# Graph attention layer on 8 cores: where TensorE applies W in the last stage

**Profile.** The page is one execution under the profiler, slowest core; times in us unless marked ns, Lnnn a source line. Parts: engine busy times, 40 slices in busy tenths (PEclk is TensorE's granted clock), DMA queues, the critical chain, the costliest instruction groups (busy, mean ns, idle before and its releaser), DMA issues.

```text
span 199.2 us, 4693 instructions; the slowest of 8 cores (198.3 to 199.2 us)
## 1 busy us (share of the span) xinstructions
PE 193.1 (97%) x1710; PEld 171.9 (86%) x1710; DVE 166.5 (84%) x488; ACT 159.5 (80%) x366; POOL 23.7 (12%) x23
## 2 busy tenths in 40 slices
PE   8998999999999999999999999999999999999991
PEld 8997888888888888888888888888888888888871
DVE  0599989999999999999999999999999966015564
ACT  2788789898999999999999999999999800036653
POOL 1031922030300200030003000300210000000000
PEclk9999999999999999999999999999999999999998
DMA  5999999999999988986997689777550000000112
GB/s 123 213 355 328 401 298 327 314 337 329 306 280 296 336 283 270 294 303 235 308 314 263 253 290 313 266 271 247 211 211 5 0 0 3 0 0 30 53 53 79
DMA packets 7941, 43.80 MB, mean 220 GB/s; under 512 B 880, under 2 KB 1904, under 8 KB 3184
## 3 DMA queue, kind: packets, MB, share of 16 engines
q1 hardware_dynamic: 7776, 43.26, 66.3%
q10 hardware_dynamic: 144, 0.26, 0.5%
HBM read 42.47 MB, written 1.05 MB: 218 GB/s over the span
## 4 chain that ended last, share of the span: by engine, by line
PE 85%; DVE 7%; DMA 3%; issue 1%; ACT 1%; SPq 1%; DVEq 0%; ACTq 0%
PE acc L1069 28%; PE acc L1073 27%; PE acc L1071 27%; DMA x_own<-x_own_pairs 3%; DVE dot_out L718 3%; DVE arena L778 1%; PE acc L1102 1%; DVE arena L766 1%; DVE out_rows_sb L921 1%; SPq L388 1%; PE acc L1111 1%; PE acc L1114 1%; PE acc L1118 1%; DVE stats L678 0%; DVE x_plus L915 0%
## 5 line engine op out<-in xcount | busy, mean ns | idle before, releaser
L1069 PE MATMUL acc<-arena 128*128 128x257 f16 x512 | 139.1, 273 | 1.0 <-DVE arena L778 1.0
L1073 PE MATMUL acc<-arena 128*128 128x257 f16 x512 | 139.0, 273 | 0.0
L1071 PE MATMUL acc<-arena 128*128 128x257 f16 x512 | 137.5, 273 | 0.0
L778 DVE SCALAR_TENSOR_TENSOR arena<-r_bc,u_word,arena 128x1024 f32<-128x1024 f32 (+1 forms) x65 | 82.1, 1263 | 3.2 <-PE acc L1073 2.9
L475 ACT ACTIVATE arena<-arena 128x1024 bf16<-128x1024 int32 x64 | 66.4, 1042 | 0.0
L1069 PEld LDWEIGHTS acc<-arena 128*128 128x128 f16 x512 | 50.1, 98 | 7.9 <-DVE arena L778 1.8
L1073 PEld LDWEIGHTS acc<-arena 128*128 128x128 f16 x512 | 50.1, 98 | 6.2
L1071 PEld LDWEIGHTS acc<-arena 128*128 128x128 f16 x512 | 50.1, 98 | 6.2
L526 ACT ACTIVATE arena<-arena,value_scale 128x256 f16<-128x256 f32 x64 | 30.0, 495 | 2.9 <-DVE value_scale L747 2.8
L766 DVE SCALAR_TENSOR_TENSOR arena<-arena,value_scale 128x256 f16<-128x256 f32 x64 | 30.1, 481 | 0.7 <-ACT arena L526 0.7
L452 POOL TENSOR_TENSOR rstd<-var_eps,neg_half 128x8 f32<-128x8 f32 (+1 forms) x9 | 15.6, 1738 | 113.8 <-DVE var_eps L707 109.9
(11 more groups left out here) (73 smaller groups left out, 103.0 us busy)
## 6 DMA issues: line engine op xcount, KB each, us to landing
arena<-adj_columns SPq DMA_DIRECT2D x31, 1024.0 KB, 7.8
arena<-x_nodes SPq DMA_DIRECT2D x6, 1024.0 KB, 10.3
x_own<-x_own_pairs SPq DMA_DIRECT2D x4, 256.0 KB, 5.9
arena<-adj_columns SPq DMA_DIRECT2D x2, 512.0 KB, 9.3
arena<-x_nodes SPq DMA_DIRECT2D x2, 512.0 KB, 12.9
out_rows<-out_rows_sb SPq DMA_DIRECT2D x8, 128.0 KB, 1.7
score_sb<-w_columns_attn ACTq DMA_DIRECT2D x1, 258.0 KB, 5.6
w_sb<-w_rows SPq DMA_DIRECT2D x1, 256.0 KB, 8.0
```

The lines of the kernel that those rows point to most:

```text
L778: nc.vector.scalar_tensor_tensor(out=word[:, j % WORD_RING, rows], in0=r_bc[:, rows], scalar=u_word[:, j:j + 1], in1=mask[:, j % MASK_RING ...
L1069: nc.tensor.matmul(sums, high, value_high, start=(j == 0), stop=False)
L1071: last = nc.tensor.matmul(sums, high, value_rest, start=False, stop=False)
L1073: last = nc.tensor.matmul(sums, rest, value_high, start=False, stop=(j == TILES - 1))
```

**Starting point.**

- time, median of 3 runs: 201.51 us (201.39 to 201.53)
- span of the profiled execution, slowest core: 199.2 us
- spans of the 8 cores: 198.3 to 199.2 us
- mean granted TensorE clock of that core: 0.997
- PE (TensorE matmul) busy: 193.1 us, 97%
- DVE (VectorE) busy: 166.5 us, 84%
- ACT (ScalarE) busy: 159.5 us, 80%
- share of PE in the chain that ended last: 85%

**Computes.**

```
def _L0_gnn_ref(adjacency, features, W, attn):   # features [8192,256], W [256,256]
    h = features @ W
    s1 = h @ attn[:OUT_F, 0]
    s2 = h @ attn[OUT_F:, 0]
    e = jax.nn.leaky_relu(s1[:, None] + s2[None, :], negative_slope=0.2)
    e = jnp.where(adjacency > 0, e, -9e15)
    attention = jax.nn.softmax(e, axis=1)
    h_prime = attention @ h
    return jax.nn.elu(h_prime)
h = jnp.maximum(_layernorm(x, axis=-1), 0.0)
x = x + _L0_gnn_ref(adj, h, L0_gnn_W, L0_gnn_attn)
```

**Modification.** TensorE applies W to row tile t-2 right after the transposes of row tile t-1 and ahead of the remaining held node tiles of row tile t; W for row tile 6 comes ahead of the last transposes. For all row tiles but the last it waits for mean_rest ahead of the first of the six matmuls. ScalarE takes the elu of row tile t-2 ahead of the scaling of row tile t, and VectorE adds x for row tile t-2 ahead of the reciprocal of row tile t. The instructions are the same; HELD, HELD_BEFORE and HELD_BEFORE_FIRST are 5, 1 and 3 in both.

```diff
 # ScalarE
             for t in range(OWN):
                 if t > 0:
                     keep_high(t - 1)
-                mean_of(t)
                 if t >= W_LAG:
                     elu_neg(t - W_LAG)
-                    if t == OWN - 1:
-                        keep_high(t)
                     elu_exp(t - W_LAG)
-            for t in range(OWN - W_LAG, OWN):
-                elu_neg(t)
-                elu_exp(t)
+                mean_of(t)
+            elu_neg(OWN - 2)
+            keep_high(OWN - 1)
+            elu_exp(OWN - 2)
+            elu_neg(OWN - 1)
+            elu_exp(OWN - 1)
 # VectorE
                 if t > 0:
                     keep_rest(t - 1)
-                denominator(t)
-                if t == OWN - 1:
-                    check_rows()
                 if t >= W_LAG:
                     add_x(t - W_LAG)
-                    if t == OWN - 1:
-                        keep_rest(t)
+                denominator(t)
+                if t >= W_LAG:
                     finish_rows(t - W_LAG)
+            check_rows()
             add_x(OWN - 2)
+            keep_rest(OWN - 1)
             finish_rows(OWN - 2)
 # TensorE, apply_w
                 pe.wait_ge(mean_high_ready, t + 1)
+                if t < OWN - 1:
+                    pe.wait_ge(mean_rest_ready, t + 1)
 # TensorE, the steps
                 add_held(t, 0, before)
                 transpose_means(t - 1)
-                add_held(t, before, HELD)
                 if t >= W_LAG:
                     apply_w(t - W_LAG)
+                add_held(t, before, HELD)
+            apply_w(OWN - 2)
             transpose_means(OWN - 1)
-            apply_w(OWN - 2)
```

**Estimate beforehand.** TensorE was taken to set the pace in the last stage. Waits of 3.0 us, less 0.15, plus 0.66 for W moved the last transposes 3.5 us; less 0.2 in the tail, +3.3 gave 204.8 us, between 204.1 and 205.5.

**After the run.** Change in run time: +1.9%.

The changed kernel takes 205.33 us (205.25 to 205.52, 4 runs) and the kernel before, beside it, 201.45 us (201.36 to 201.53, 4 runs): a ratio of 1.0193, 95% interval 1.0181 to 1.0206.

A forecast was written before the change was run, and what follows sets the result against it.

The forecast's parts named there:

- The main cause: Ahead of the transposes in steps 3 to 7: TensorE waits 0.93 - 0.33 = 0.60 us each, 3.0 us in all.
- The rival, the queue order on the other engines: From the experiments: older elu and residual ahead of scaling and reciprocal on ScalarE and VectorE delay the handoff; no chance given.
- The W ahead of the last row sum: Ahead of the last transposes: W for row tile 6 makes the last row sum end 0.66 us later.
- a wait that the kernel before had: Ahead of one pair of transposes in the last stage: the old 0.15 us wait goes, contained in the new waits.
- The tail: VectorE's add of x for the last row tile, late behind row tiles 5 and 6, comes sooner, giving back 0.2 us.

**Why the prediction was right: the handoff had lost its cover.**

The forecast was 204.8 us, between 204.1 and 205.5, slower; measured were 205.33 us against 201.45, +3.88 us where the sum had +3.3.

**The main cause, as forecast.** The prediction said that the transposes of a row tile would lose their cover: TensorE would wait 0.60 us ahead of five of them, 3.0 us in all. It does. Between the end of a row sum and its transposes lie a reciprocal on VectorE and a scaling on ScalarE, 0.94 us in all (row sum issued at 183.95, transposes at 184.89). Before, TensorE had W and one held node tile to do meanwhile, 0.66 + 0.33 = 0.99 us; the change moved W ahead of the sum and left 0.33 us. TensorE now waits ahead of five pairs of transposes, 0.68 us once and 0.60 us four times: 3.08 us of the 3.88. Two more runs show that the wait is the handoff less its cover: with one, two and three held node tiles (0.33, 0.66, 0.99 us) beside the handoff the changed kernel waits 0.60, 0.27 and 0.03 us ahead of a pair of transposes, these come 3.18, 2.85 and 2.61 us apart, and the kernel is slower than the one before by 3.88, 2.09 and 0.84 us, each against the kernel before measured beside it.

**The rival, the queue order on the other engines: not the cause.** The change also puts the elu and the residual add of an older row tile ahead of the scaling and the reciprocal. With the old order put back on ScalarE and VectorE, and only TensorE's changed, the kernel was still 3.75 us slower and the transposes still 3.18 us apart.

**The W ahead of the last row sum: right in size, named by the wrong row tile.** The prediction put the 0.66 us to W for row tile 6, as it now stands ahead of the last transposes. That W is not ahead of the last sum; it fills the last handoff. The W that delays the last sum is that of row tile 5, moved ahead of the last four held node tiles. With the end put back to the order before, from the held node tiles of the last row tile on, W for row tile 5 runs behind the sum again, and the last transposes came 2.53 us after the ones ahead in place of 3.18 us. The sum had the right 0.66 us, for a W that it didn't name.

**Where the sum was short.** It moved the last transposes by 3.51 us (3.0 of waits, 0.66 of W, less 0.15); measured were 3.95 us (20.49 us from first to last against 16.54). Three terms make up 0.40 of the missing 0.44 us:
- The sum took off 0.15 us as a wait that the kernel before had. That was the idle figure of a weight load at 180.61. In the trace before, the last matmul ahead of it starts at 180.47 and has issued by 180.58, so TensorE's own wait was 0.03 us (rows below). This is 0.12 us.
- In the first of the five waits the reciprocal also queues behind the residual add of row tile 0, which the change put ahead of it: 0.68 us for 0.60. This is 0.08 us; with the old queue order on ScalarE and VectorE these transposes came 2.52 us after the ones ahead, for 2.61.
- Transposes that TensorE has had to wait for cost more. When they run on without a wait, the next matmul starts 0.22 us behind their first (185.72 to 185.94 before the change), and after a wait 0.27 us (184.89 to 185.16). Four pairs that didn't wait before do so now: 0.2 us.

```profile
180.47 0.27 PE L1073 MATMUL acc<-arena 128*128 128x257 f16 x1
180.61 0.20 PEld L1102 LDWEIGHTS acc<-ident,mean_rows 128*128 128x128 f32 x2 [0.15 <-ACT mean_rows L610]
180.61 0.44 PE L1102 MATMUL acc<-ident,mean_rows 128*128 128x128 f32 x2
...
180.89 0.27 PE L1069 MATMUL acc<-arena 128*128 128x257 f16 x1
```

**The tail**, from the last transposes to the end. The prediction had VectorE's late residual add come 0.2 us sooner. It does: it starts 0.42 us after the last relu starts (199.47 to 199.89), before 0.60 us. With the old queue order on VectorE and ScalarE this stretch kept its 3.34 us of before, so the gain comes from their new queue order. But the last operation also needs the exponential, which ends at 200.31 together with the add, and the chain that ended last now passes through it: the last operation starts 0.52 us after the add starts, before 0.45 us. Of the 0.18 us gained 0.12 us are left (3.22 us from the last transposes to the end, before 3.34), where the sum had 0.2.

With 3.95 - 0.12 = 3.83 us the trace accounts for nearly all of the measured 3.88. The spans of the profiled cores are 4.3 us apart (199.2 and 203.5 us): the other 0.43 us lies ahead of the first transposes (176.70 and 177.13), where the two kernels do the same, and where the cores of one execution of the kernel before differ by more (first matmul of these transposes at 175.67 to 176.76 us).

**What to carry to other kernels.**

Before an operation is moved earlier on the busiest engine, ask what its old place was covering. Here W had been the cover of a handoff over two other engines; list for each handoff its length and the work issued beside it, and keep the second above the first. Take waits of TensorE from the distance of matmul starts less the issue time, as the idle figures of the weight loads (0.72 us) and of the matmuls (0.44 us) stand on either side of the true 0.60 us. A small idle figure of a weight load can be almost no wait at all: 0.15 us stood for 0.03.

**What the runs showed of the hardware.**

- A pair of fp32 transposes takes 0.05 us more of TensorE's issue when it had to wait for its input: 0.27 against 0.22 us, also after a wait of only 0.03 us (180.61 to 180.89 in the kernel before). Without a wait the transposes' weight load starts at 185.66, 0.06 us ahead of their first matmul at 185.72 and beside the matmul before; after a wait both start at 184.89. The Trainium skill, page "TensorE: Matmul & The Clock Gate", section "Step-by-step: what each phase is for", says that weight loads are pulled ahead of matmuls in flight while matmuls keep their order. The trace agrees for a pair that didn't wait. From the start of the weight load to the next matmul it is the same time in both cases, 0.28 us (185.66 to 185.94) and 0.27 us (184.89 to 185.16), so what a wait takes away is this head start.
- The handoff from TensorE over VectorE and ScalarE and back was 0.93 to 0.94 us wherever TensorE waited for it and no other VectorE operation held up the reciprocal, whether W ran on TensorE behind the sum (the last row tile before the change) or a held node tile and then nothing. The two operations in it last 0.17 and 0.48 us. Of the other 0.29 us, 0.21 lie between the issue of the last matmul and the start of the reciprocal (183.95 to 184.16), 0.03 ahead of the scaling and 0.05 ahead of the transposes.
- The granted clock of TensorE stayed at its upper level, 2.4 GHz (1.00 in the stretch from 184.89 to 188.07 us), through waits of 0.60 us in every 3.18.
